# Two-modality cross attention on eight cores: four products from unsplit 32-bit operands, modalities in sequence, first projection by batch

**Trace summary.** How to read it: one execution, slowest core, us unless ns; L and a number is a source line. 1 busy time by engine, 2 the same in 40 slices (tenths; PEclk the granted TensorE clock), 3 DMA queues, 4 the chain that set the end, 5 groups by cost and what they waited for, 6 DMA issues and landing times.

```text
span 111.3 us, 1548 instructions; the slowest of 8 cores (106.3 to 111.3 us)
## 1 busy us (share of the span) xinstructions
PE 92.5 (83%) x508; PEld 77.5 (70%) x508; DVE 88.3 (79%) x154; ACT 58.8 (53%) x112; POOL 64.1 (58%) x60
## 2 busy tenths in 40 slices
PE   6974997959964999996467907999999999989990
PEld 6954996949852388895266606788989888767890
DVE  1033779899749999999999999999399798999341
ACT  4435389516099999347366206895698802310200
POOL 6006349998382169999039797000429979659600
PEclk9999579999998599999999995589999999999998
DMA  2989998978897696000000000000000000002222
GB/s 28 256 219 301 291 316 261 253 123 172 93 281 307 165 208 241 0 6 0 0 0 0 0 0 0 0 6 0 0 0 0 0 0 3 0 6 94 94 94 94
DMA packets 4765, 10.88 MB, mean 98 GB/s; under 512 B 531, under 2 KB 1043, under 8 KB 4758
## 3 DMA queue, kind: packets, MB, share of 16 engines
q1 hardware_dynamic: 4758, 10.79, 36.1%
HBM read 9.74 MB, written 1.05 MB: 97 GB/s over the span
## 4 chain that ended last, share of the span: by engine, by line
DVE 34%; DMA 24%; PE 20%; issue 8%; POOL 6%; ACT 4%; SPq 2%; ACTq 0%; DVEq 0%; POOLq 0%
DMA w_raw<-in_vo_dram 14%; PE prod L304 11%; DMA w_raw<-in_qk_dram 9%; DVE scratch L860 7%; PE turn L304 6%; DVE z2T L757 5%; DVE c_row L872 4%; POOL x_in L1103 3%; DVE z L809 3%; DVE tT L760 2%; DVE bv_col L863 2%; DVE y L902 2%; PE turn L431 2%; DVE r_sb L833 2%; POOL y_rstd L1053 1%
## 5 line engine op out<-in xcount | busy, mean ns | idle before, releaser
L1032 POOL TENSOR_TENSOR region<-w_raw,region 128x770 fp32r<-128x770 f32 x8 | 16.1, 2027 | 8.1 <-ACT region L544 8.1
L304 PE MATMUL turn<-z2T,tT 128*128 128x256 f32 (+1 forms) x96 | 16.7, 328 | 2.5 <-DVE tT L760 2.5
L304 PE MATMUL prod<-region 128*128 128x258 f32 (+1 forms) x72 | 14.4, 357 | 3.3 <-POOL region L1032 1.2
L304 PEld LDWEIGHTS turn<-z2T,tT 128*128 128x128 f32 x96 | 14.0, 190 | 4.5 <-DVE tT L760 2.9
L304 PEld LDWEIGHTS prod<-region 128*128 128x128 f32 x72 | 11.9, 220 | 5.2 <-POOL region L1032 1.4
L544 ACT ACTIVATE region<-w_raw 128x770 fp32r<-128x770 f32 x12 | 10.2, 847 | 7.3 <-DMA w_raw<-in_vo_dram 3.9
L304 PE MATMUL turn<-WA,cT 128*128 128x512 f32 x48 | 11.7, 396 | 0.0
L1032 POOL TENSOR_TENSOR vo<-w_raw,vo 128x770 fp32r<-128x770 f32 x4 | 7.9, 1985 | 5.7 <-ACT vo L544 5.7
L757 DVE TENSOR_TENSOR region<-w_raw,region 128x770 fp32r<-128x770 f32 x4 | 4.2, 1039 | 8.3 <-ACT region L544 8.3
L1035 POOL TENSOR_TENSOR u_prod<-u_prod 128x514 f32<-128x514 f32 x6 | 7.4, 1240 | 5.5 <-ACT u_prod L544 5.2
L304 PEld LDWEIGHTS turn<-WA,cT 128*128 128x128 f32 x48 | 8.9, 188 | 1.9
(11 more groups left out here) (112 smaller groups left out, 215.1 us busy)
## 6 DMA issues: line engine op xcount, KB each, us to landing
w_raw<-in_qk_dram SPq DMA_DIRECT2D x8, 385.0 KB, 10.5
w_raw<-in_vo_dram SPq DMA_DIRECT2D x4, 770.0 KB, 12.3
x_in<-in_x_dram SPq DMA_DIRECT2D x2, 512.0 KB, 10.2
fcW<-in_L_xattn_fc_W_dram SPq DMA_DIRECT2D x1, 1024.0 KB, 21.1
out_dram<-y SPq DMA_DIRECT2D x3, 256.0 KB, 2.1
z<-in_ctx_dram SPq DMA_DIRECT2D x1, 512.0 KB, 13.7
z<-in_fside_BxSxS_dram SPq DMA_DIRECT2D x1, 512.0 KB, 17.1
out_dram<-y SPq DMA_DIRECT2D x2, 128.0 KB, 1.8
```

The lines of the kernel that those rows point to most:

```text
L304: return nc.tensor.matmul(out, l, r, start=start, stop=stop)
L1032: return nc.gpsimd.tensor_tensor(out, in_, h.bitcast(F32), ALU.subtract)
```

**Starting point.**

| engine | busy us | share of span | instructions |
|---|---|---|---|
| TensorE matmul | 92.5 | 83% | 508 |
| VectorE | 88.3 | 79% | 154 |
| ScalarE | 58.8 | 53% | 112 |
| GpSimd | 64.1 | 58% | 60 |

**Task.**

```python
def _cma(x1, x2, ...):                       # once per modality m = 0 (a), 1 (v)
    x1n = _ln(x1, ln1_g, ln1_b); x2n = _ln(x2, ln2_g, ln2_b)
    q = x1n @ Wq + bq                        # 256x512 @ 512x512
    k = x2n @ Wk + bk; v = x2n @ Wv + bv     # 256x256 @ 256x512
    attn = softmax(q @ k.T * 512 ** -0.5)
    return (attn @ v) @ Wo + bo
output = _cma(text, audio, ...) + _cma(text, video, ...) + text
return _ln(output, ln_g, ln_b) @ fc_W + fc_b + output
```

**Patch.**

`M`, the scores, `WA` and the context product take their operands as plain 32-bit values in one matmul instead of three matmuls of parts. With that go the high and low parts of the key, query, value and output weights, of `t`, of the context in both layouts and of the probabilities. `project`, `output`, `linear` and the constant rows keep their parts. The value and output weights get a buffer of their own (`vo`) beside `qk`, so no load waits for a buffer. The order of loads has the text earlier and `fcW` last; the vectors come by ScalarE's queue. The first modality's projection runs per batch (twice 256 columns) between the weight products. The dot of the value bias with `ln2_b` on VectorE is replaced by `shift_row`, four passes over the finished `WA` banks. The last norm transposes the centred row and multiplies by the reciprocal deviation after the last product.

```diff
-                sp.dma_start(w_raw[m][:, half, :],
+                sp.dma_start(vo[m][:, half, :],
...
             def joined_weights(m, e):
-                    mm(M_banks[m][j][:, 0:KW], qk_hi[:, e, at], qk_hi[:, e, 0:KW], e == 0, False)
-                pe.wait_ge(qk_lo_done[m][e], 1)
...
-                    mm(M_banks[m][j][:, 0:KW], qk_hi[:, e, at], qk_lo[:, e, 0:KW], False, False)
-                    last = mm(M_banks[m][j][:, 0:KW], qk_lo[:, e, at], qk_hi[:, e, 0:KW], False, e == EC - 1)
+                    last = mm(M_banks[m][j][:, 0:KW], qk[m][:, e, at], qk[m][:, e, 0:KW], e == 0, e == EC - 1)
...
+            def project_batch(k, b):
+                rows = slice(b * S, (b + 1) * S)
+                for c in range(DC):
+                    pe.wait_ge(M_lo_done, c + 1)
+                    pe.wait_ge(zx_lo, b * DC + c + 1)
+                    at = slice(k * P, (k + 1) * P)
+                    for q, (l, r) in enumerate(passes(M_hi[:, 0, c, at], M_lo[:, 0, c, at], z1T_hi[:, c, rows], z1T_lo[:, c, rows])):
+                        last = mm(t_banks[k][:, rows], l, r, c == 0 and q == 0, c == DC - 1 and q == 2)
...
             def scores(k):
-                        for q, (l, r) in enumerate(passes(tT_hi[:, i, q_at], tT_lo[:, i, q_at], z2T_hi[:, i, k_at], z2T_lo[:, i, k_at])):
-                            last = mm(turn[k][:, t * S:(t + 1) * S], l, r, j == 0 and q == 0, j == D2C - 1 and q == 2)
+                        last = mm(s_banks[k][:, t * S:(t + 1) * S], tT[:, i, q_at], z2T[:, i, k_at], j == 0, j == D2C - 1)
...
             def output_weights(i):
-                    for q, (l, r) in enumerate(passes(vo_hi[m][:, e, at], vo_lo[m][:, e, at], vo_hi[m][:, e, KW:], vo_lo[m][:, e, KW:])):
-                        last = mm(prod[k][:], l, r, e == 0 and q == 0, e == EC - 1 and q == 2)
+                    last = mm(WA_banks[k][:], vo[m][:, e, at], vo[m][:, e, KW:], e == 0, e == EC - 1)
...
             def context(k):
-                        for q, (l, r) in enumerate(passes(z2r_hi[:, m, n, at], z2r_lo[:, m, n, at], PT_hi[:, k, k_at], PT_lo[:, k, k_at])):
-                            last = mm(prod[k][:, j * S:(j + 1) * S], l, r, kt == 0 and q == 0, kt == T - 1 and q == 2)
+                        last = mm(WA_banks[k][:, j * S:(j + 1) * S], z2[:, m, n, at], PT[:, k, k_at], kt == 0, kt == T - 1)
...
             warm_up()
-            for n in range(4):
-                joined_weights(0, n)
-            for n in range(3):
-                joined_weights(1, n)
-            turn_z1(0, 2)
-            turn_z1(2, 4)
-            joined_weights(1, 3)
-            project(0)
-            project(1)
+            joined_weights(0, 0)
+            joined_weights(0, 1)
+            turn_z1(0)
+            joined_weights(0, 2)
+            joined_weights(0, 3)
+            project_batch(0, 0)
+            project_batch(1, 0)
+            joined_weights(1, 0)
+            joined_weights(1, 1)
+            turn_z1(1)
+            project_batch(0, 1)
+            project_batch(1, 1)
             key_term(0)
...
+            joined_weights(1, 2)
+            turn_z2(0)
+            turn_z2(1)
+            joined_weights(1, 3)
+            scores(0)
+            scores(1)
             project(2)
             project(3)
...
-            def value_bias(m):
-                for e in range(EC):
-                    nc.vector.tensor_tensor_reduce(scratch[:], w_raw[m][:, e, 0:D2], b2_rows[:, m, :], 1.0, 0.0,
-                                                   ALU.mult, ALU.add, bv_dot[:, m, e:e + 1]).then_inc(bv_dots, 1)
...
+            def shift_row(i):
+                nc.vector.scalar_tensor_tensor(c_row[:], WA_banks[k][:], vcol("ln2_b", m, j), c_row[:], ALU.mult,
+                                               ALU.add).then_inc(c_parts, 1)
```

More of the change, by code:

```diff
@@ L68, in build @@
         turn = [ctx.enter_context(nc.psum_tensor(f"turn{k}", [P, 512], F32)) for k in range(4)]
[L70 to L78, removed]
+        M_banks = (prod, prod)
+        z1T_banks = turn
+        t_banks = turn
+        u_banks, r_bank = (turn[3], prod[2]), prod[3]
+        z2T_banks = (turn[2], turn[3], prod[0], prod[1])
+        s_banks = (turn[0], turn[1], prod[2], prod[3])
+        WA_banks = (turn[2], turn[3], prod[0], prod[1])
+        row_banks = (prod[3], turn[3])
+        o_banks = (turn[0], prod[2], turn[1], prod[3])
+        y_banks = (turn[2], prod[0], turn[3], prod[1])
+        vo = [sb(f"vo{m}", [P, EC, W_COLS]) for m in (0, 1)]
         M = sb("M", [P, 2, 2, DC, KW], F32R)
@@ L116, in build @@
         exp_sum, exp_inv = sb("exp_sum", [P, 4, T]), sb("exp_inv", [P, 4, T])
[L119 to L124, removed]
-        first.close()
[L126 to L130, removed]
+        first = ExitStack()
+        qk = [sb(f"qk{m}", [P, EC, W_COLS], stack=first) for m in (0, 1)]
+        first.close()
+        fc = sb("fc", [P, 2, DC, D], F32R)
+        fill = sb("fill", [P, 2 * EC * W_COLS - 2 * DC * D])
         WA = sb("WA", [P, 2, 2, D2C, D], F32R)
@@ L306, in joined_weights @@
             def joined_weights(m, e):
-                pe.wait_ge(qk_hi_done, m * EC + e + 1)
+                pe.wait_ge(qk_loaded[m][e], 16)
                 for j in range(DC):
+                    if m == 1 and e == 0:
+                        pe.wait_ge(query_products, j + 1)
                     at = slice(KW + j * P, KW + (j + 1) * P)
-                    mm(M_banks[m][j][:, 0:KW], qk_hi[:, e, at], qk_hi[:, e, 0:KW], e == 0, False)
-                pe.wait_ge(qk_lo_done[m][e], 1)
-                for j in range(DC):
-                    at = slice(KW + j * P, KW + (j + 1) * P)
-                    mm(M_banks[m][j][:, 0:KW], qk_hi[:, e, at], qk_lo[:, e, 0:KW], False, False)
-                    last = mm(M_banks[m][j][:, 0:KW], qk_lo[:, e, at], qk_hi[:, e, 0:KW], False, e == EC - 1)
+                    last = mm(M_banks[m][j][:, 0:KW], qk[m][:, e, at], qk[m][:, e, 0:KW], e == 0, e == EC - 1)
                     if e == EC - 1:
                         last.then_inc(M_full, 1)
-                if m == 0 and e < EC - 1:
-                    last.then_inc(qk0_used, 1)
             def key_term(m):
@@ L379, in turn_z2 @@
                 m, j = divmod(k, D2C)
[L380 to L385, removed]
+                pe.wait_ge(z2_ready, TILES * (m + 1))
+                if m == 1:
+                    pe.wait_ge(query_products, DC + j + 1)
+                elif j == 1:
+                    pe.wait_ge(u_ready, 1)
                 for n in range(TILES):
@@ L391, in scores @@
                 m, b = divmod(k, B)
-                pe.wait_ge(t_lo, max(2 * m + 2, k + 1))
-                pe.wait_ge(zc_lo, 2 * m + 2)
+                pe.wait_ge(t_ready, 2 * m + 2)
+                pe.wait_ge(zc_ready, 2 * m + 2)
+                if k == 3:
+                    pe.wait_ge(r_ready, 1)
                 for t in range(T):
@@ L430, in turn_probs @@
                     for t in range(T):
-                        last = nc.tensor.transpose(turn[k][:, kt * S + t * P:kt * S + (t + 1) * P],
+                        last = nc.tensor.transpose(s_banks[k][:, kt * S + t * P:kt * S + (t + 1) * P],
                                                    probs[:, k, t, kt * P:(kt + 1) * P], ident[:])
@@ L453, in output @@
                 pe.wait_ge(c_lo, 2 * b + 2)
-                pe.wait_ge(pt_lo, n + 1)
+                pe.wait_ge(pt_ready, (1, 3, 2, 4)[n])
+                if n == 3:
+                    pe.wait_ge(rows_ready, 1)
                 for m in (0, 1):
@@ L459, in output @@
                         for q, (l, r) in enumerate(passes(cT_hi[:, k, at], cT_lo[:, k, at], WA_hi[:, m, j, :], WA_lo[:, m, j, :])):
-                            last = mm(turn[n][:], l, r, (m, j, q) == (0, 0, 0), (m, j, q) == (1, D2C - 1, 2))
+                            last = mm(o_banks[n][:], l, r, (m, j, q) == (0, 0, 0), (m, j, q) == (1, D2C - 1, 2))
                 last.then_inc(o_full, 1)
@@ L465, in turn_y @@
                 pe.wait_ge(c_lo, 4)
-                pe.wait_ge(rows_ready, 1 if n < 2 else 2)
+                if n == 2:
+                    pe.wait_ge(rows_ready, 2)
                 for c in range(DC):
-                    last = nc.tensor.transpose(prod[n][:, c * P:(c + 1) * P], yn[:, n, c * P:(c + 1) * P], ident[:])
+                    last = nc.tensor.transpose(y_banks[n][:, c * P:(c + 1) * P], yn[:, n, c * P:(c + 1) * P], ident[:])
                 last.then_inc(yt_full, 1)
@@ L518, in _ @@
             turn_probs(2)
+            turn_probs(3)
             output_weights(3)
             context(0)
-            turn_probs(3)
             context(2)
             context(1)
+            context(3)
             constant_row(0)
             output(0)
-            context(3)
             output(1)
@@ L572, in hi_M, with hi_z1 @@
                 copy(M_hi[:, m, j, :], M_banks[m][j][:, 0:KW], scale=g1s[:, m * DC + j:m * DC + j + 1]).then_inc(M_hi_done, 1)
-            def hi_z1(k):
```

(186 more changed lines are left out.)

340 lines of the change are left out of this document (118 added, 222 removed).

**Forecast.** TensorE was taken to bound the kernel from about 70 us on and to wait before that. 111.5 us plus 4 us of net TensorE work minus 11 us of idle time gave 104.5 us, range 99.5 to 110.

**Outcome.** Faster: a run takes 10.1% less time than it did.

The kernel after took 100.34 us in the median of four runs (100.22 to 100.74), the kernel before 111.64 us: ratio 0.8986, 95% interval 0.8924 to 0.9048. That is 11.3 us off, where 7.1 us had been forecast (104.5 us, range 99.5 to 110). The profiled execution of the kernel after took 100.22 us; its slowest core spans 98.3 us, the eight cores lie between 97.5 and 98.3 us, and the granted clock was 1.00 on all of them (0.936 to 0.969 before).

What follows compares the result with a forecast made beforehand.

Steps and rivals of the forecast that it cites:

- Direction and mechanism: Whole kernel: idle time of TensorE goes as other engines fall well below it, 11 us removed; faster by over 2%: 0.83.
- Which engine held it: Between 50 and 70 us: TensorE busy 12.1 us of 20, VectorE 19.3 with value-bias dots, constant rows and low parts.
- Price of the unsplit products: The 80 products on TensorE: 0.46 us for 256 columns and 0.90 for 512, against 0.39 and 0.73 split.
- The other reading: The 80 products: 0.205 us per 32-bit record at full clock, about 24 us more, kernel 125 us; slower had chance 0.07.
- the net work of TensorE, +4 us: TensorE's products: +7 us at most for unsplit ones, about 3 us of it already in the time before.
- The idle time that stays: TensorE: 8 of 18.8 us stay, in first load, text's norm, one softmax wait, and last result and store.
- Its start, 111.5 us: Whole kernel: the time before, from which the forecast adds 4 us and takes off 11 us.
- The tail: From the context on: gets no shorter, being matmul-bound before and after.
- The free buffer: Before 50 us: a `vo` load stands 15.9 us in the chain; loading it at once helps remove TensorE's idle time.

**Why the kernel became 11.3 us faster and the forecast said 7.1.**

The main cause is that the low parts are no longer made, and above all no longer made on GpSimd beside VectorE: TensorE waited for VectorE, and VectorE for GpSimd. At full clock the kernel before spanned 107.3 to 108.3 us (three core records); with the four products unsplit and everything else left as it was, order and shared weight buffer included, 99.2 us in the median of five; the whole change, 98.0 us. With the parts put back for the output weights of the second modality alone, 8 of the 80 products, the kernel after took 105.2 instead of 100.2 us.

That is the cause at equal clock. In device time the dropped parts alone gained nothing on their chip, 116.2 beside 115.1 us of the kernel before, since 30 of 40 core records fell below a clock of 0.87. The 11.3 us are had only together with the new schedule, under which none of 64 core records fell below 0.996; why it keeps the clock stays open.

**Direction and mechanism: right.** The forecast was that idle time of TensorE goes, because other engines make it wait. The two traces agree: TensorE is busy 92.5 us in both, idle 18.8 and 5.8 us.

**Which engine held it: only half right.** The forecast put the wait between 50 and 70 us down to VectorE's own load, value-bias dots, constant rows and low parts. The rows of the chain before show something else in that stretch:

```profile
59.34 1.98 DVE scratch L860
...
61.36 0.42 DVE scratch L860
...
62.30 1.94 DVE scratch L860
64.28 2.17 DVE bv_col L863
```

GpSimd's timeline before has in the same stretch (start and length in us):

```profile
57.40 3.65 POOL L1032 TENSOR_TENSOR vo<-w_raw,vo 128x770 fp32r<-128x770 f32 x2 [4.69 <-ACT vo L544]
62.01 1.95 POOL L1032 TENSOR_TENSOR vo<-w_raw,vo 128x770 fp32r<-128x770 f32 x1 [0.96 <-ACT vo L544]
63.92 4.83 POOL L1032 TENSOR_TENSOR z2r<-z,z2r 128x1024 fp32r<-128x1024 f32 x2
```

The same dot takes 0.42 us or 1.98 us, and an addition of 128x4 elements takes 2.17 us. The two long dots end at 61.3 and 64.2 us, 0.3 us after a subtraction does (61.05 and 63.96 us), and the two short ones start while GpSimd is idle between 61.05 and 62.01 us. VectorE was counted busy while it waited for GpSimd, whose subtractions of 128x770 and 128x1024 take about 2 us each. The runs showed it twice: 14 such subtractions put back into the kernel after, read by nobody, cost about 7 us on the cores with a clock near 0.98; four of them, with their copies, stretched four row operations from 3.10 to 8.96 us, and TensorE waited 3.8 us behind these. The SBUF page of the Trainium skill (SBUF — State Buffer, "SBUF: two separate sides") says that VectorE and GpSimd share one pair of ports under an exclusive lock held for a whole instruction, taken by a VectorE operation with two SBUF inputs against a GpSimd operation that reads SBUF, or by one in a two-port performance mode. The traces agree: the row operation on `c_row`, with two inputs from SBUF, took 2.2 us beside a subtraction, 0.75 us without.

**Price of the unsplit products: right.** Estimated 0.46 and 0.90 us for 256 and 512 columns, measured 0.475 and 0.906 us. (Two records of 0.11 us for each 128 columns make 0.44 and 0.88 us; the forecast wrote 0.02 us more.) The other reading, in which a warm-up record of 0.205 us is the price at full clock and the kernel takes 125 us, was ruled out by these prices. Its sum did not follow either: two records of 0.205 us for each 128 columns are 0.82 and 1.64 us, 42 us more than the split products for all 80, and not 24.

**The step that failed was the net work of TensorE, +4 us.** The forecast added 7 us for the four kinds of product and took 3 us off, since in the time before some of them already ran longer. Measured was 0.0. The four kinds together went from 41.8 to 44.4 us: query-key weights 15.0 and 15.1 us, output weights 14.4 and 14.5, scores 6.2 and 7.2, context 6.2 and 7.6. The products for the key term (3.5 and 2.0 us) and the transposes of the probabilities (3.0 and 2.1 us) gave nearly the same back. At the steady price of fp32r, 0.39 and 0.73 us, the four kinds would have taken 36.6 us before, 7.8 us less than after. So the 7 us were about right, and 5.2 us instead of 3 us of them were already in the time before.

The low clock is a large part of that. In three stretches after waits of TensorE the kernel before was granted 0.72, 0.72 and 0.57 on average over 6, 6 and 8 us. By those means 1.7 + 1.7 + 3.4 = 6.8 us of full clock were not granted, about 1.1 us of it in idle time. With the waits of the kernel before filled by unread products, its parts kept, the clock stood at 1.00 in those stretches, and the same work took less: output weights 12.2 instead of 14.4 us, key term 2.1 instead of 3.5, query-key weights 14.3 instead of 15.0, transposes of the probabilities 2.6 instead of 3.0, 4.7 us in all. 2.9 us of these belong to the four kinds; the rest of their 5.2 us is mostly the query-key weights, 14.3 us against 12.5 at the steady price, though the clock was full. The gain in span was smaller, 108.6 to 107.6 us in the medians, as the unread products take time of TensorE too.

**The idle time that stays: 8 us forecast, 5.8 measured.** No wait was left in the softmax. On the spans the two terms, 4.0 and 2.2 us, make 6.2 us, the distance from 104.5 to 98.3 us. On the times only 4.2 us were missed, and that is in part luck: the forecast ran spans and times together. Its start, 111.5 us, is the measured time and also nearly the span of the profiled execution, 111.3 us, but wherever both are on record for one execution the time is 1.7 to 1.9 us above the span.

**The tail: right.** The forecast was that the stretch from the context on gets no shorter. From the first context product to the end it is 34.7 us before (76.6 to 111.3) and 34.8 us after (63.5 to 98.3). The context products in it take 1.4 us more; a group of transposes of the probabilities (0.6 us) no longer stands in it, and a wait of 0.3 us is gone.

**The free buffer: overrated.** The forecast counted the late load of `vo` (15.9 us in the chain) among what goes. Giving those weights a buffer of their own on top of the unsplit products changed nothing (99.4 and 99.2 us at full clock). With the products unsplit this load still stands in the chain, 18% of the span with either buffer, so its length in the chain did not tell what it cost.

**What stays open.** At full clock order, loads, value bias and last norm together are worth about 1 us (99.2 to 98.0), from five core records that spread from 98.2 to 102.8 us; the batch-wise first projection alone, taken back in the new schedule, cost 2.6 us at full clock (100.6 against 98.0), so the pieces do not add up. In measured time they are worth far more, because the unsplit products in the old order took 116.2 us: 30 of 40 core records fell below a clock of 0.87, while none of 64 of the kernel after fell below 0.996. Which property of the new order keeps the clock isn't settled. It isn't the free loads (with unsplit products and a buffer of their own for the value and output weights, 62 of 80 records were low). It isn't the waits of TensorE alone (with unsplit products in the old order and these waits filled, 8 of 48 records stood near 0.83 and 4 near 0.90). Taking back the batch-wise first projection brought shorter falls (11 of 32 core records between 0.95 and 0.98). The runs were also made on three chips, which may differ in how readily the clock falls, and the kernel after was not run on the chip of the two kernels with 30 of 40 and 62 of 80 low records, nor on that of the whole first projection.

**What to carry to other kernels.**

Before splitting a product to save TensorE cycles, price the making of its parts: here three fp32r matmuls were cheaper than one 32-bit product by 0.17 us for 512 columns, and the parts of eight such products cost 5.1 us through GpSimd, VectorE and the clock (1.5 us on the two core records that kept the full clock). A short VectorE operation that takes the length of a GpSimd one beside it may be waiting, as the 2 us dots were here, however busy its row reads; look at the least and the greatest duration in a group before calling an engine the limit. An idle stretch of TensorE can be paid twice, once as the wait and once as the low clock on the products behind it: behind a wait of 3.8 us eight records took 6.59 us where they take 3.54 us at full clock.

**What the runs showed of the hardware that was not expected.**

The granted clock reads 1.00 during the warm-up at the start, but its 22 records take 4.7 us, 0.21 us each; 15 of the same products put into a wait of the unsplit kernel in the old order, at 35 us, took 3.51 us for 30 records, 0.117 us each. That fits the lower of the two levels, 1.2 GHz, in the first 5 us, although the column reads full clock there (an inference from these durations alone).

Besides that level a granted clock of 0.81 appeared on both of two neighbouring cores at a time (0 and 1, 2 and 3, 4 and 5, 6 and 7): in all executions of the experiments, wherever one core of such a pair has a mean clock below 0.87, the other has too, 111 times. In the worst executions it lasted to the end of the kernel; it made a 99 us span one of 109 to 115 us. It comes and goes with the kernel: 62 of 80 core records of the unsplit products with a buffer of their own were low, and none of 32 of the kernel before with its waits filled, on the same chip.
